# Third attention layer in halves of the heads on 32x64 TensorE tiles, its normalisation moved off VectorE

## The diff under test

A unit becomes a quarter of the key heads' pairs for both sequences of a tile: rows are the 128 tokens of the tile. Scores are made for a half of the heads (two units) by 8 matmuls on 32x64 tiles into four banks, from packed queries, and the key tile has 4 copies in place of 8. VectorE masks two units and takes their maxima in one instruction of 128x1024. The sums of the exponentials are taken for both sequences at once, and both slots share one bank for values and sums, so the values of one tile wait for the normalised attention of the tile before. The bias of the output projection is added to the residual on GpSimd during the MLP. Centring and scaling go to ScalarE (with two more one-column steps on GpSimd for the bias), gamma and beta to GpSimd. The value tiles are loaded by DMA in place of a GpSimd copy. The core of the diff:

```diff
+                def keys3(i, u):
+                    if not is_first(i):
+                        pool.wait_ge(s3_made[KT * u + KT - 1], i)
+                    for b in range(BT):
+                        last = nc.gpsimd.tensor_tensor(k3z[:, u, b, :, :], spread(k3T[:, SLOTS * i + u, b, :], 1, GROUPS),
+                                                       spread(four_mask[:, :], 2, S), ALU.mult)
+                    last.then_inc(k3z_made[u], 1)
...
+                def mlp_trip(i):
+                    for u in range(SLOTS):
+                        n = SLOTS * i + u
+                        pool.wait_ge(x3_kept[u], i + 1)
+                        nc.gpsimd.tensor_tensor(x3o[:, n, 0, :, :, :].rearrange("p b e s -> p (b e s)"), x_tok[:, n, :], l3_bo[:, :],
+                                                ALU.add).then_inc(x3o_made, 1)
+
+                each_trip(pool, mlp_trip)
 
                 def deviation3(i, u):
                     pool.wait_ge(moments3_made[u], i + 1)
-                    nc.gpsimd.tensor_tensor(rstd3[:, u:u + 1], moments3[:, u, 1:2], l3_eps[:, :], ALU.add).then_inc(with_eps3[u], 1)
-                    pool.wait_ge(with_eps3[u], i + 1)
+                    nc.gpsimd.tensor_tensor(rstd3[:, u:u + 1], moments3[:, u, 1:2], l3_eps[:, :], ALU.add).then_inc(rstd3_steps[u], 1)
+                    pool.wait_ge(rstd3_steps[u], 4 * i + 1)
                     nc.gpsimd.tensor_tensor(rstd3[:, u:u + 1], rstd3[:, u:u + 1], rsqrt_power[:, 0:1], ALU.pow)\
-                        .then_inc(rstd3_made[u], 1)
+                        .then_inc(rstd3_steps[u], 1)
+                    pool.wait_ge(rstd3_steps[u], 4 * i + 2)
+                    nc.gpsimd.tensor_tensor(less_mean[:, u:u + 1], moments3[:, u, 0:1], rstd3[:, u:u + 1], ALU.mult)\
+                        .then_inc(rstd3_steps[u], 1)
+                    pool.wait_ge(rstd3_steps[u], 4 * i + 3)
+                    nc.gpsimd.tensor_tensor(less_mean[:, u:u + 1], zeros[:, :], less_mean[:, u:u + 1], ALU.subtract)\
+                        .then_inc(rstd3_steps[u], 1)
+
+                def deliver3(i, u):
+                    pool.wait_ge(normed3_made[u], i + 1)
+                    if not is_first(i):
+                        pool.wait_ge(stored[u], 16 * i)
+                    nc.gpsimd.tensor_tensor(result[:, u, :], normed3[:, u, :], l3_gamma[:, :], ALU.mult).then_inc(scaled[u], 1)
+                    pool.wait_ge(scaled[u], i + 1)
+                    nc.gpsimd.tensor_tensor(result[:, u, :], result[:, u, :], l3_beta[:, :], ALU.add).then_inc(result_made[u], 1)
...
+                def scores3(i, h):
+                    u, m = h // KT, h % KT
                     pe.wait_ge(q3_kept[u], i + 1)
                     pe.wait_ge(k3z_made[u], i + 1)
-                    if k >= 2 or not is_first(i):
-                        pe.wait_ge(s3_kept[(k - 2) % UT], reached(i, k - 2))
+                    if h >= 1 or not is_first(i):
+                        pe.wait_ge(s3_masked[(2 * h - 1) % UT], reached(i, 2 * h - 1))
                     else:
-                        pe.wait_ge(gelu_made[2 + k], TRIPS)
-                    nc.tensor.matmul(b_s3[k % 2][:, :], qz[:, u, m, b, :, :], k3z[:, u, b, :, :], start=True, stop=True)\
-                        .then_inc(s3_made[k % UT], 1)
+                        for j in range(UPS):
+                            pe.wait_ge(gelu_made[j], TRIPS)
+                    for r in range(QUARTERS):
+                        rows = slice(r * GROUPS * L3_D, (r + 1) * GROUPS * L3_D)
+                        for b in range(BT):
+                            last = nc.tensor.matmul(b_s3[b * S:(b + 1) * S, r, :], q2[rows, u, m, b, :], k3z[rows, u, b, :, :],
+                                                    start=True, stop=True)
+                    last.then_inc(s3_made[h], 1)
...
+                def values3(i, h):
+                    u, m = h // KT, h % KT
+                    if m == 0:
+                        pe.wait_ge(v3z_in[u], 16 * (i + 1))
+                        if u or not is_first(i):
+                            pe.wait_ge(att3_made[1 - u], i + u)
                         else:
-                            pe.wait_ge((v2_kept[1], x3_kept[1])[u], TRIPS)
-
-                    for w, col in ((v3z[:, u, b, :, :, :], 0), (None, H)):
-                        for j in range(QUARTERS):
-                            for g in range(2):
-                                row = g * S + j // 2 * 4 * L3_D
-                                at = col + m * P + b * S
-                                o = j % 2
-                                last = nc.tensor.matmul(b_o3[u][row:row + 4 * L3_D, at:at + S],
-                                                        w[:, j // 2, 2 * o:2 * o + 2, :] if w is not None else ones3[:, o, :, :],
-                                                        pT[:, k % UT, j, g * S:(g + 1) * S], start=(o == 0), stop=(o == 1))
-                    if k % UT == UT - 1:
+                            pe.wait_ge(x3_kept[1], TRIPS)
+                    for p in range(2):
+                        pe.wait_ge(p3T_kept[(2 * h + p) % UT], reached(i, 2 * h + p))
+
+                    for b in range(BT):
+                        for p in range(2):
+                            for r in range(QUARTERS):
+                                nc.tensor.matmul(
+                                    b_o3[r * GROUPS * L3_D:(r + 1) * GROUPS * L3_D, m * P + b * S:m * P + (b + 1) * S],
+                                    v3z[:, u, b, r % 2, 2 * p:2 * p + 2, :], pT[:, 2 * h + p, r, b * S:(b + 1) * S],
+                                    start=(p == 0), stop=(p == 1))
+                    for p in range(2):
+                        for r in range(QUARTERS):
+                            last = nc.tensor.matmul(b_sum3[r * GROUPS * L3_D:(r + 1) * GROUPS * L3_D, m * P:(m + 1) * P],
+                                                    ones3[:, p, :, :], pT[:, 2 * h + p, r, :], start=(p == 0), stop=(p == 1))
+                    if m == KT - 1:
                         last.then_inc(o3_made[u], 1)
 
                 def out_project3(i, u):
                     pe.wait_ge(att3_made[u], i + 1)
...
                 def keep_queries3(i, u):
                     act.wait_ge(q3_made[u], i + 1)
                     if not is_first(i):
-                        act.wait_ge(s3_made[UT - 1], reached(i, UT * (u + 1) - 1 - UNITS))
+                        act.wait_ge(s3_made[KT * u + KT - 1], i)
                     for m in range(KT):
-                        for g in range(2):
-                            rows = slice(g * S, (g + 1) * S)
-                            last = nc.scalar.activation(qz[rows, u, m, :, g, :],
-                                                        b_q3[rows, m * P:(m + 1) * P].rearrange("p (b s) -> p b s", b=BT),
-                                                        ACT.Identity, bias=l3_bq[rows, m:m + 1], scale=L3_D ** -0.5)
+                        last = nc.scalar.activation(q2[:, u, m, :, :].rearrange("p b s -> p (b s)"), b_q3[:, m * P:(m + 1) * P],
+                                                    ACT.Identity, bias=l3_bq[:, m:m + 1], scale=L3_D ** -0.5)
                     last.then_inc(q3_kept[u], 1)
...
+                def normalise_rows3(i, u):
+                    act.wait_ge(rstd3_steps[u], 4 * i + 4)
+                    if not is_first(i):
+                        act.wait_ge(scaled[u], i)
+                    nc.scalar.activation(normed3[:, u, :], res[:, u, :], ACT.Identity, bias=less_mean[:, u:u + 1],
+                                         scale=rstd3[:, u:u + 1]).then_inc(normed3_made[u], 1)
...
-                def maxima3(i, k):
-                    u, b = k // UT, k // KT % BT
-                    dve.wait_ge(s3_made[k % UT], reached(i, k))
+                def mask3(i, k):
+                    h, p = k // 2, k % 2
+                    dve.wait_ge(s3_made[h], i + 1)
                     if k >= UT or not is_first(i):
-                        dve.wait_ge(p3T_made[(k - UT) % UT], reached(i, k - UT))
-                    s = sc[:, k % UT, :, :].rearrange("p h (g n) -> p (h g) n", g=2)
-                    nc.vector.tensor_tensor(s, b_s3[k % 2][:, :].rearrange("p (h n) -> p h n", h=KVH),
-                                            spread(ff_mask[:, BT * (SLOTS * i + u) + b, :], 1, KVH),
-                                            ALU.add).then_inc(s3_kept[k % UT], 1)
-                    dve.wait_ge(s3_kept[k % UT], reached(i, k))
-                    nc.vector.reduce_max(nmax[:, k % UT, :], s, AX.X, negate=True).then_inc(nmax3_made[k % UT], 1)
+                        dve.wait_ge(p3T_made[k % UT], reached(i, k - UT))
+                    nc.vector.tensor_tensor(sc[:, k, :, :].rearrange("p r (g n) -> p r g n", g=2),
+                                            b_s3[:, :, p * P:(p + 1) * P].rearrange("p r (g n) -> p r g n", g=2),
```

(179 more changed lines are left out.)

99 lines of the change are left out of this document (38 added, 61 removed).

## The computation

```python
q = hidden_state @ Wq + bq                 # 32 heads of 8
k = encoder_hidden_state @ Wk + bk         # 8 heads of 8
v = encoder_hidden_state @ Wv + bv
scores = einsum('bkgld,bksd->bkgls', q, k) / sqrt(8) + encoder_attention_mask
out = einsum('bkgls,bksd->bkgld', softmax(scores), v)
x = out @ Wo + bo + hidden_state
return (x - mean(x)) * rsqrt(var(x) + 1e-6) * gamma + beta
```

## Where the time went without the edit

| what | value |
|---|---|
| time, median of 3 runs | 389.55 us (389.35 to 390.15) |
| the profiled execution | 389.25 us, span 387.2 us |
| busy over the span | PE 334.7, VectorE (DVE) 227.4, ScalarE (ACT) 179.0, GpSimd (POOL) 110.4 us |
| third layer, mask add on DVE (line 1734), 128x512 | 683 ns, 32 times |
| third layer, maxima on DVE (line 1738), 128x512 | 686 ns, 32 times |
| third layer, score matmul on PE (line 1350) | 609 ns, 64 records |
| third layer, maxima subtracted on POOL (line 1099), 128x512 | 1057 ns, 32 times |
| third layer, exponential on ACT (line 1589) | 630 ns, 32 times |
| third layer, transposed copy on ACT (line 1595), 32 in the window from 285 us | 572 ns |
| third layer, masked keys on POOL (line 1078), 128x512, 12 in that window | 1164 ns |
| third layer, reciprocal on DVE (line 1744), 128x256 | 1747 ns, 8 times |
| second layer, maxima over 128x1024 on DVE (line 1651) | 1225 ns, 16 times |
| second layer, score matmul on 32x64 tiles (line 1179), 256 columns | median 385 ns, 256 records |

### Its profile

One profiled execution on the slowest core, in us unless ns is written; L12 is line 12 of the kernel. 1 busy time (PEld: TensorE's weight loads), 2 busy tenths in 40 slices (PEclk: granted clock), 3 DMA queues, 4 the chain that ended last, 5 costly groups with the idle time before them and its releaser, 6 DMA issues.

```text
span 387.2 us, 9969 instructions
## 1 busy us (share of the span) xinstructions
PE 334.7 (86%) x3856; PEld 262.0 (68%) x3856; DVE 227.4 (59%) x476; ACT 179.0 (46%) x466; POOL 110.4 (29%) x177
## 2 busy tenths in 40 slices
PE   4889978899959997987897699999999989889861
PEld 3678867799937776765675488888866656555440
DVE  4297886345524667555756440000256899999976
ACT  2455544255515656555655351231556534454430
POOL 3010140000013234414413231000046665576421
PEclk9999998999979999999999899999999999999986
DMA  5901099024401111011000000000000000000000
GB/s 143 330 30 55 27 269 139 0 56 82 111 0 41 45 42 42 14 32 41 0 0 3 2 2 27 2 0 0 29 0 15 17 14 14 31 14 14 15 15 27
DMA packets 25841, 16.84 MB, mean 43 GB/s; under 512 B 16080, under 2 KB 24272, under 8 KB 25808
## 3 DMA queue, kind: packets, MB, share of 16 engines
q1 hardware_dynamic: 25808, 16.38, 15.9%
HBM read 9.03 MB, written 1.05 MB: 26 GB/s over the span
## 4 chain that ended last, share of the span: by engine, by line
PE 43%; DVE 16%; issue 6%; ACT 4%; POOL 1%; DVEq 0%; POOLq 0%; ACTq 0%
PE psum L1316 7%; PE psum L1301 7%; PE psum L1188 4%; PE psum L1141 4%; DVE sc L1734 4%; PE psum L1205 4%; DVE rsum L1744 3%; PE psum L1161 3%; PE psum L1220 2%; PE psum L1179 2%; PE psum L1350 2%; DVE res L1752 2%; PE psum L1154 2%; DVE nmax L1738 2%; DVE res L1764 2%
## 5 line engine op out<-in xcount | busy, mean ns | idle before, releaser
L1099 POOL TENSOR_TENSOR sc<-sc,nmax 128x512 f32<-128x512 f32 x32 | 33.8, 1057 | 76.4 <-DVE nmax L1738 76.4
L1589 ACT ACTIVATE sc<-sc 128x512 f32<-128x512 f32 x32 | 20.2, 630 | 43.5 <-POOL sc L1099 43.3
L1495 ACT COPY pT<-psum 128x512 f32<-128x512 f32 x32 | 18.7, 585 | 39.9 <-PE psum L1188 39.9
L1651 DVE TENSOR_REDUCE nmax<-psum 128x8 f32<-128x1024 f32 x16 | 19.6, 1225 | 29.1 <-PE psum L1179 29.1
L1360 PEld LDWEIGHTS psum<-ident,sc 128*128 128x128 f32 x128 | 14.0, 140 | 30.4 <-ACT sc L1589 26.4
L1350 PE MATMUL psum<-k3z,qz 128*128 128x512 f32 x64 | 33.4, 609 | 0.5
L1799 DVE TENSOR_TENSOR x_tok<-psum,x_tok 128x256 f32<-128x256 f32 (+1 forms) x8 | 3.4, 425 | 45.7 <-PE psum L1316 45.7
L1565 ACT ACTIVATE gT<-psum,columns 128x256 f32<-128x256 f32 x32 | 13.4, 469 | 33.4 <-PE psum L1301 33.4
L1301 PE MATMUL psum<-yT,mlp_w 128*128 128x256 f32 (+1 forms) x128 | 28.6, 379 | 0.0
L1316 PE MATMUL psum<-mlp_w,gT 128*128 128x256 f32 x128 | 28.4, 379 | 0.0
L1360 PE MATMUL psum<-ident,sc 128*128 128x128 f32 x128 | 19.8, 277 | 9.4 <-ACT pT L1595 9.4
(11 more groups left out here) (166 smaller groups left out, 761.4 us busy)
## 6 DMA issues: line engine op xcount, KB each, us to landing
mlp_w<-in_mlp_w SPq DMA_DIRECT2D x2, 1024.0 KB, 9.3
ring<-hT SPq DMA_DIRECT2D x8, 256.0 KB, 2.4
squares<-in_squares SPq DMA_DIRECT2D x1, 1536.0 KB, 10.8
x_ring<-in_x SPq DMA_DIRECT2D x8, 128.0 KB, 2.2
c_ring<-in_ctx SPq DMA_DIRECT2D x8, 128.0 KB, 2.3
l_weights<-in_l_weights SPq DMA_DIRECT2D x1, 1024.0 KB, 5.4
c_ring<-hT SPq DMA_DIRECT2D x8, 128.0 KB, 2.3
x_ring<-hT SPq DMA_DIRECT2D x8, 128.0 KB, 2.3
```

The costliest lines, as they stand in the source:

```text
L1099: nc.gpsimd.tensor_tensor(s, s, spread(nmax[:, k % UT, :], 2, S), ALU.add).then_inc(s3_less_max[k % UT], 1)
L1589: nc.scalar.activation(sc[:, k % UT, :, :], sc[:, k % UT, :, :], ACT.Exp).then_inc(p3_made[k % UT], 1)
```

## Expected

The prediction took VectorE to bound the third layer's steady part; 389.5 us less 11.4 over eight tiles and 2.3 at the end gave about 375.8 us, range 369.5 to 383.

## Measured

The kernel now needs 1.4% more time.

The changed kernel takes 395.41 us (395.1 to 395.8) against 389.8 us: ratio 1.0145, 95% interval 1.0128 to 1.0163. It is slower by 1.45%, and outside the range of the forecast.

A forecast was written before the change was run, and what follows sets the result against it.

The forecast's parts named there:

- VectorE sets the pace, so the pace falls with its work: Steady third layer: VectorE, busy 19.36 of 20 us, sets the pace; taking 3.2 us per tile off it shortens the tile.
- 12.37 falls to about 9.2 us a tile: Third layer: 3.2 us less VectorE work per tile, before stalls that make it 9.4 to 9.5 us.
- TensorE has room for that: Third layer: TensorE can follow about 9.2 us a tile, with cheap small score tiles and half the matmuls for values.
- The shared bank for values and sums: Third layer: sharing the bank adds some stalls, so 9.4 to 9.5 us a tile is taken instead of about 9.2.
- The end: After the last values: the last reciprocal's 3.5 us delay goes, a longer GpSimd and ScalarE chain returns 1.2; 2.3 us saved.
- the forecast's terms: Third layer and end: 11.4 us saved over eight tiles at 9.45 us, and 2.3 us at the end.
- The slower case named: Third layer: halves stop overlapping, 16 at about 6.3 us take 101 us, total about 401 us; slower given 0.03.

## Afterwards

### Why the prediction was wrong

The forecast was 375.8 us; the kernel took 395.41 us, 1.45% more than before. The main cause is the order of the engines' lists that came with the change: the next tile's turned residual stream, query projection and queries stand behind this tile's exponentials and copies, so each tile waits for most of the softmax of the one before. Taking only these steps earlier in the lists of TensorE and ScalarE, with the same instructions, brought 376.25 us, 19 us less. The second part is TensorE's clock, which fell in the waits. Over five steady tiles the kernel before took 60.7 us, the changed one 68.9, the changed order with the clock held at 1.00 by unused matmuls 61.2, and the earlier queries 49.8: the order used up the whole gain, and the lower clock made a loss of it.

- **VectorE sets the pace, so the pace falls with its work.** The work was sized well, if a little low. VectorE was forecast to lose 3.2 us per tile; its busy time fell from 11.7 to 11.9 us to 8.14 us, by about 3.7. The three instructions taken off were put at their means, 883, 876 and 764 ns, which mix slow ones of the steady part (1.03 to 1.15 us) with fast ones near the end (0.42 us). GpSimd, forecast at about 8 us, had 7.57 (6.60 and 8.54 in two tiles). With the queries taken earlier the same work ran at 9.93 us a tile, where 9.4 to 9.5 was forecast.
- **The step that failed: "12.37 falls to about 9.2 us a tile".** It took the pace of the busiest engine for the pace of the tile. That held before, when VectorE was 97% busy. After it, VectorE had 58% of a tile, and a tile took 13.6 to 14.1 us, the length of a chain through four engines, which the forecast never added up: subtract, mask the next keys, subtract, exponential, copy, turn of the residual stream, query projection, values, transposes, copy, queries, scores, mask, maxima. Several entries of that chain, the next keys, the copy of the residual stream and the queries, are there by their place in the lists. Moving the key masking behind the second subtraction, with no work removed, gave 389.89 us (the clock came back too, to 0.87 to 0.95, and its part in this was not separated); taking 1.3 us of GpSimd's work per tile away outside the chain (gamma and beta) gave only 0.85 us. The full diff showed the order: before, ScalarE copied the queries ahead of an exponential, a step before TensorE needed them; now the copy stands behind that exponential and one more copy of turned probabilities, and the scores come right after. The forecast did not read it.
- **"TensorE has room for that".** It had room, and the room itself cost time. With waits of 1.2 to 1.7 us several times a tile the granted clock fell from 1.00 (2.4 GHz) to 0.66 over a slice of 10 us, partly at the lower level of 1.2 GHz: the query projection took 1.16 us at the full clock and 2.08 us at the lower one. Unused matmuls in those waits held the clock at 1.00 and gave 390.46 us with tiles of 12.2 us, so the clock cost 5 of the 19 us between the two orders (7.7 by the five tiles), and the order the rest. The two are not independent: the better order brought the clock back by itself. The Trainium skill, "TensorE: Matmul & The Clock Gate", section "HAM oscillation — how this bites in real kernels", tells of a kernel whose matmuls wait for data in every tile and fall back to half clock every time, and advises a loop that keeps them together. This trace agrees in kind, with 1.00 and 0.66 in turn; here the clock fell in every second tile, and the waits were for other engines.
- **The shared bank for values and sums** was expected to add stalls. The trace shows no wait of the values for the normalised attention of the tile before, which is what the sharing makes them wait for. The one wait of matmuls for a normalised attention is that of the last output projection, 2.3 us against 2.7 us before. The waits show no cost of the shared bank.
- **The end.** 3.5 us of waiting ahead of the last reciprocal were to go and 1.2 us to be added; the first happened, and the end from that reciprocal on grew by 1.6 us (9.6 to 11.2).
- **The time of the better order.** That the kernel with the earlier queries lies at 376.25 us, next to the forecast, is in part luck. In its profile the third layer, from the MLP's last matmuls on, took 94.4 us, where the forecast's terms make 90.7 (104.4 less 13.7); the parts ahead of it ended 2.1 us earlier than before, which the forecast did not count.
- **The slower case named** was 401 us by halves that run one after the other. The side it named was right and the mechanism was not: the halves of one tile did overlap, and it was the next tile's first scores that overlapped too little with this tile's softmax.

The Trainium skill, "Perfetto Trace Analysis", section "Identifying the Most-Contended Engine", says to optimise the engine with the highest occupancy first. The trace agrees for the kernel before, where VectorE was busy 97% of a tile; taking work off it brought it to 58%, and the time rose all the same. The same page's section "Optimization Strategy" asks for the gaps on the engine and what releases them; on TensorE the waits for the turned residual stream and the queries, 16.2 us together, led to the cause.

### What to carry to other kernels

When work is taken off the engine that sets the pace, follow one tile's chain through all the lists in the new order before the gain is counted: the pace is the longer of the busiest engine and the loop from one tile to the next. In lists that run in order, put short steps that start the next tile (turning its input, its projection, its copy) ahead of the long waits of this tile. If nobody is saturated after such a change, change only the order first.

### What the runs showed of the hardware

- The TensorE clock went down and up again from slice to slice within one layer: 0.66 from 340 to 350 us, 1.00 from 350 to 360 and 0.66 from 360 to 370 us. Ahead of a fall the engine was idle 1.35 us, worked 0.63 us and was idle 1.70 us; eight matmuls then took 2.08 us in place of 1.16 us. With the queries taken ahead, waits of 1.40 and 0.43 us in a tile left it at 1.00.
- GpSimd takes 0.64 us for a 128x256 product where a 128x512 sum takes 1.04 us: half the size is more than half the time. The forecast had 0.53 us.
- In the kernel before, VectorE was slower while GpSimd worked, as the forecast supposed. Of the 24 instructions of VectorE that add the output bias or apply gamma and beta, the 15 that ran while GpSimd was in a 128x512 instruction took 1.03 to 1.15 us, and the 9 that did not took 0.42 to 0.43 us. No run took GpSimd's work away to test it. Two of one line (start us, us):

```profile
350.15 1.14 POOL L1099 TENSOR_TENSOR sc<-sc,nmax 128x512 f32<-128x512 f32 x1 [2.06 <-DVE nmax L1738]
...
350.42 1.15 DVE L1764 TENSOR_TENSOR res<-res,rows_in 128x256 f32<-128x256 f32 x1
...
372.88 0.42 DVE L1764 TENSOR_TENSOR res<-res,rows_in 128x256 f32<-128x256 f32 x1
```
